# Hypergraph layer and attention layer on one core: the sums of squares and the last tile of the X product change places in TensorE's order

**Profile.** How to read it: one execution, slowest core, us unless ns; L and a number is a source line. 1 busy time by engine, 2 the same in 40 slices (tenths; PEclk the granted TensorE clock), 3 DMA queues, 4 the chain that set the end, 5 groups by cost and what they waited for, 6 DMA issues and landing times.

```text
span 915.3 us, 16205 instructions
## 1 busy us (share of the span) xinstructions
PE 862.3 (94%) x6240; PEld 817.0 (89%) x6240; DVE 671.0 (73%) x1656; ACT 493.5 (54%) x1048; POOL 222.5 (24%) x203
## 2 busy tenths in 40 slices
PE   5879999999999999999999999999999999999985
PEld 5769998989999898999989899998999989899875
DVE  5785876868787686877768677686867768687674
ACT  3527356383754638375373836638374463847442
POOL 2421132222213222122232213223221322222101
PEclk9989999999999999999999999999999999999997
DMA  9010101111020110201111020111102011000001
GB/s 269 2 46 24 47 1 47 48 46 47 2 90 4 47 47 25 70 1 49 44 48 47 1 93 1 47 47 47 48 1 77 18 47 48 21 27 1 24 1 46
DMA packets 29869, 37.61 MB, mean 41 GB/s; under 512 B 2656, under 2 KB 21216, under 8 KB 29792
## 3 DMA queue, kind: packets, MB, share of 16 engines
q1 hardware_dynamic: 27936, 34.48, 11.9%
q10 hardware_dynamic: 1856, 2.10, 0.7%
HBM read 28.19 MB, written 8.39 MB: 40 GB/s over the span
## 4 chain that ended last, share of the span: by engine, by line
PE 74%; ACT 11%; POOL 6%; DVE 4%; issue 3%; DMA 1%; ACTq 0%; POOLq 0%; SPq 0%; DVEq 0%
PE ps L1063 66%; POOL square_sum L423 5%; ACT square L579 3%; PE ps L1076 3%; ACT expo L534 2%; PE ps L1135 2%; ACT att_hi L545 2%; PE ps L1106 1%; PE ps L1160 1%; ACT expo L539 1%; ACT hid_hi L566 1%; DMA x_sb<-in_x_dram 1%; ACT hid L568 1%; PE ps L1181 1%; ACT z L558 1%
## 5 line engine op out<-in xcount | busy, mean ns | idle before, releaser
L495 ACT ACTIVATE edge_hi<-ps,Be 128x256 fp32r<-128x256 f32 x128 | 51.8, 472 | 159.6 <-DVE Be L765 147.1
L432 POOL TENSOR_TENSOR rstd<-var_eps,minus_half 128x4 f32<-128x4 f32 x16 | 30.5, 1903 | 255.1 <-DVE var_eps L840 255.1
L1063 PE MATMUL ps<-edge_hi,incT 128*128 128x256 f32 (+1 forms) x512 | 86.0, 289 | 3.3 <-DVE edge_lo L768 2.4
L667 DVE TENSOR_TENSOR att_lo<-expo,att_hi 128x512 fp32r<-128x512 f32 x64 | 73.0, 1179 | 21.5 <-ACT att_hi L545 21.5
L1063 PE MATMUL ps<-node_hi,inc 128*128 128x256 f32 (+1 forms) x512 | 83.7, 285 | 1.7 <-ACT node_hi L584 1.6
L1063 PE MATMUL ps<-node_lo,inc 128*128 128x256 f32 x512 | 82.4, 283 | 0.0
L1063 PE MATMUL ps<-edge_lo,incT 128*128 128x256 f32 x512 | 82.2, 282 | 0.0
L1063 PEld LDWEIGHTS ps<-edge_hi,incT 128*128 128x128 f32 x512 | 70.6, 191 | 4.4 <-issue 2.8
L1063 PEld LDWEIGHTS ps<-node_hi,inc 128*128 128x128 f32 x512 | 70.7, 191 | 2.5 <-ACT node_hi L584 2.5
L1063 PE MATMUL ps<-wk_hi,XT_hi 128*128 128x260 f32 (+1 forms) x256 | 70.3, 356 | 1.0 <-DVE XT_lo L667 1.0
L1063 PEld LDWEIGHTS ps<-edge_lo,incT 128*128 128x128 f32 x512 | 70.4, 190 | 0.7 <-DVE edge_lo L776 0.4
(11 more groups left out here) (144 smaller groups left out, 2230.4 us busy)
## 6 DMA issues: line engine op xcount, KB each, us to landing
adj_sb<-in_adj_dram SPq DMA_DIRECT2D x16, 1024.0 KB, 5.3
x_sb<-in_x_dram SPq DMA_DIRECT2D x16, 512.0 KB, 4.8
out_dram<-out_sb SPq DMA_DIRECT2D x16, 512.0 KB, 3.2
adjT<-in_L_gnn_W_dram ACTq DMA_DIRECT2D x2, 512.0 KB, 8.2
X_pair<-in_L_gnn_Wk_dram ACTq DMA_DIRECT2D x1, 768.0 KB, 11.0
z<-in_L_gnn_Wv_dram ACTq DMA_DIRECT2D x1, 256.0 KB, 11.6
z<-in_L_gnn_aw_dram SPq DMA_DIRECT2D x1, 256.0 KB, 6.4
z<-in_L_gnn_bk_dram SPq DMA_DIRECT2D x2, 128.0 KB, 6.9
```

Source lines behind the costliest of these rows:

```text
L432: eng.tensor_tensor(rstd0[:, :], var_eps0[:, :], minus_half[:, :], ALU.pow).then_inc(rstd0_ready, 1)
L495: eng.activation(edge_hi[:, t, 0:D], src, ACT.Copy, scale=Be[:, t:t + 1]).then_inc(edge_hi_ready, 1)
L667: eng.tensor_tensor(dst, src, high.bitcast(f32), ALU.subtract).then_inc(done, 1)
L1063: last = eng.matmul(dst[:, 0:width], stationary, moving, start=(n == 0), stop=(n == len(terms) - 1))
```

**Timings so far.**

- median of 3 runs: 916.63 us (915.16 to 917.18)
- the profiled execution, its own time: 917.11 us
- its span: 915.3 us
- TensorE busy: 862.3 us (94%)
- VectorE busy: 671.0 us (73%)
- ScalarE busy: 493.5 us (54%)
- GpSimd busy: 222.5 us (24%)
- mean granted TensorE clock: 0.967
- chain that ended last: TensorE, ScalarE, GpSimd, VectorE: 74%, 11%, 6%, 4%
- chain: GpSimd's `square_sum` at L423: 5%

**Computes.**

```python
# layer 0: hypergraph convolution, H = (adj != 0), twice, with relu and layer norm in between
m   = Be * (H^T @ (x @ W^T));  out = Dn * (H @ m) + b
h   = layer_norm(relu(conv(x, adj, W1, b1)), gamma, beta)
x   = layernorm(x + conv(h, adj, W2, b2) + x)
# layer 1: attention over the nodes of a sample
e   = leaky_relu(sj[None, :] + si[:, None] + ab)
T   = A * exp(e) / (row sums)            # A is adj
H   = X @ Wk[0] + (T @ X) @ Wk[1] + (T @ T @ X) @ Wk[2] + biases
out = layernorm(x + relu(H))
```

**Change tried.** In `body` of TensorE the last tile of the X product is issued ahead of the sums of squares instead of behind them. Nothing else is touched.

```diff
@@ -1261,8 +1261,9 @@
                 z10_product(r, 2)
                 if first_layer:
                     hidden_product(s)
+                z10_product(r, 3)
+                if first_layer:
                     sum_squares(s)
-                z10_product(r, 3)
                 first_hop(r)
                 if first_layer:
                     gather2(s)
```

**Predicted.** TensorE was taken to bound the kernel in each of 15 steps; 1.4 us of wait plus 1.6 us of clock, less about 0.3 us, gave 2.7 us a step, 40 us in all: 877 us, range 871 to 900.

**Effect.** Run time went down by 3.6%.

The changed kernel takes 882.97 us (882.07 to 884.0, 4 runs) against 915.89 us (915.11 to 917.18, 4 runs): a ratio of 0.964, with a 95% interval from 0.9622 to 0.9657. The profiled execution has a span of 880.7 us (before: 915.3) and a mean granted clock of 0.991 (before: 0.967). TensorE's busy time went down by 17.7 us, to 844.6, though it has the same 6240 instructions to do: part of the gain is faster products, not only less waiting. (PEld is TensorE's loading of weights, DVE is VectorE, ACT ScalarE, POOL GpSimd.)

A forecast was written before the change was run, and what follows sets the result against it.

The forecast's parts named there:

- The wait and the filling: Ahead of the sums of squares: the last X tile's 1.4 us fill the wait for GpSimd; sums start as before.
- The first hop's new wait: At the first hop's start: its first tile needs VectorE's second addition, giving back about 0.3 us a step.
- The clock: Behind the sums of squares: a low stretch of 1.0 us instead of 2.4 us keeps the clock up, saving 1.6 us.
- 2.7 us, times 15 = 40 us: Gain per step with a first layer: 1.4 + 1.6 = 3.0 us, less about 0.3 us, taken for all 15.
- The side branch: Hidden statistics ahead of the second gather: its input moves forward by about as much as the gather, so it keeps up.

**Why the prediction was right in its causes and too large in its sum.**

**The main cause.** TensorE waited 1.4 us for GpSimd ahead of the sums of squares in each of 15 steps, and in most of them that wait, together with the 0.9 us of single-column products behind it, also brought the granted clock down from its full level (1.00, 2.4 GHz) to half (1.2 GHz) for a while: over 3.4 us that begin 1.2 us after the first of these products its mean was 0.50 to 0.67, which cost about 1.5 us more (such a step took 54.43 us, one that kept its clock 52.89). Moving the last X tile, which needs nothing from GpSimd, into the wait took both away: 882.97 us instead of 915.89 us. With the wait merely filled by useless products, and the order left as it was, the kernel took 899.19 us, against 917.11 us of the kernel before in the runs beside it: the clock's share alone is some 18 us. With the wait taken away instead (the sums covering only two of four squared tiles) and the old order kept, it took 880.84 us, about as little as with the changed order. So the order by itself is worth nothing; what counts is that TensorE has useful wide products to do while GpSimd adds.

**The wait and the filling.** The prediction said that the tile's 1.4 us would fill the wait and that the sums would begin when they did. They did: the 21.0 us of waits for the sums fell to none, and a step that had kept its clock before went from 52.89 to 51.89 us. The fit is tight: GpSimd's last addition ends 0.05 us ahead of the sums in the trace after, so a slower one would be waited for again.

**The first hop's new wait.** The prediction gave back 0.3 us a step for a wait on VectorE's second addition. The trace shows the hop 1.26 us behind the first of the sums, 0.21 us of it idle; with the wait filled by useless products, the next product followed the sums after 0.91 us. So 0.35 us were given back, and from the steps (1.4 - 1.00) 0.4 us. With the old order and no wait for GpSimd the hop stood still for 0.38 us at the same place, so VectorE's chain (low parts of the attention weights, then these additions) looks like the next limit there; no run made it faster to see.

**The clock.** The prediction held it likelier that a low stretch of 1.0 us would leave the clock up, for no other reason than that it is less than half of the 2.4 us before, and the clock stayed at 1.00 in all 15 steps. Whether the length of the low stretch matters, also without idle time in it, was then tried: ten single-column products instead of four in the new order, 2.3 us of them with no idle time ahead, brought the clock down again in 13 of 15 steps, and the time went to 917.7 us. The DMA traffic in those stretches is not the cause: with the wait filled the clock was 1.00 at a DMA share of 0.94, and with the longer sums 0.61 at a share of 0.00. The page "TensorE: Matmul & The Clock Gate" of the Trainium skill, section "HAM oscillation — how this bites in real kernels", tells of waits of some 3 to 5 us between groups of products, after each of which the next group starts at half clock. The trace before agrees on the half clock behind a wait (a mean of 0.53 over 3.4 us in the step at 470 us), but here 1.4 us of waiting with 0.9 us of single-column products behind it were enough, and three of 15 such steps kept their clock.

**The step that failed** is the term "2.7 us, times 15 = 40 us". It was read off one step, at 470 us, and the clock's loss was counted for all 15. The trace of before has it in 12; three steps with the same 1.4 us wait and the same sums kept 1.00. Also, a step that lost it gained 2.54 us, not 2.7 (1.4 for the wait and 1.54, not 1.6, for the clock, less 0.4, not 0.3, for the hop). By the steps the sum is 12 × 2.54 + 3 × 1.00 = 33.5 us, and the medians differ by 32.9 us. The range of 871 to 900 us held the time; the point, 877 us, lay 6 us below it.

**The side branch** kept up, as predicted: the second gather waited for its inputs once in either trace, for 1.65 us at about 47 us, ahead of the 15 steps, and in none of them.

**What stays open.** Three of 15 equal low stretches left the clock alone, and the wait ahead of them is 1.4 us as in the others. The trace before shows a pattern: from the step at 308 us on, the clock falls 0.9 us behind the first of the sums and about 0.2 us later in each further step, up to 2.3 us; the step after that keeps its clock, and in the next the fall comes early again, at 0.8 us. In the windows the mean climbs with it, to 0.64 and 0.67, ahead of 1.00 and then 0.55. With the ten products it climbs likewise, to 0.68 and 0.67, ahead of the two steps that keep 1.00. What sets the moment of the fall was not tried. The count of 12 is that of one profiled execution: 13 executions of the kernel before took 914.48 to 921.77 us, the shortest at a mean clock of 0.969 and the longest at 0.962, and at 1.54 us a step the 7.3 us between them would be some five lost steps, an estimate. Open is also whether idle time alone, without the single-column products, would lower the clock in this place.

**What to carry to other kernels.**

Where the busiest engine is TensorE, price a wait twice: its length, and what the granted clock shows for the products behind it; here 1.4 us of waiting cost about 2.9 us in 12 of 15 steps. Products of one column do not keep the clock up either: 2.3 us of them brought it down here without any idle time. So put independent wide products between a wait and such products, or into the wait. And before multiplying one step's price by the number of steps, look at the clock in every one of them: the windows view gives all 15 in one table.

**What the runs showed of the hardware that was not expected.**

- Adding work made the kernel faster: six more 512-column products per step, whose result is thrown away, took 917.11 us to 899.19 us.
- 2.3 us of back-to-back single-column products brought the clock down as 1.4 us of idle time and 0.9 us of such products did, in 13 and 12 of 15 steps; 0.9 us of them alone never did, in 45 steps of three kernels (the changed one, the one with the wait filled, the one without a wait).
- The 2.2 us wait ahead of the last first hop, idle time without single-column products, lowered the clock in three of the five traces (before, with the wait filled, without a wait: 0.52 to 0.55 over the 3.4 us behind it) and left it at 1.00 in two (the changed kernel and the one with ten products): the same wait can cost some 1.4 us more or nothing.
